# A fused attention and feed-forward kernel: v turned by VectorE blocks and transfers instead of TensorE, the substitution moved into PSUM, and a three-step pipeline in place of four

**Profile.** One profiled execution on the slowest core, in us unless ns is written; L12 is line 12 of the kernel. 1 busy time (PEld: TensorE's weight loads), 2 busy tenths in 40 slices (PEclk: granted clock), 3 DMA queues, 4 the chain that ended last, 5 costly groups with the idle time before them and its releaser, 6 DMA issues. The chain is left out here.

```text
span 3381.2 us, 116979 instructions
## 1 busy us (share of the span) xinstructions
PE 3202.0 (95%) x51008; PEld 2181.8 (65%) x51008; DVE 2463.0 (73%) x5802; ACT 1749.5 (52%) x3306; POOL 1094.8 (32%) x904
## 2 busy tenths in 40 slices
PE   6799999999999999999999999999999999879998
PEld 3466666666666666666666666666666666645554
DVE  6677777777777777777777777777777777645554
ACT  5455555555555555555555555555555555433332
POOL 1443443333343443333343443333343343200000
PEclk8899999999999999999999999999999999989999
DMA  5233233222333222222332223222232223200000
GB/s 144 57 53 64 47 51 52 44 63 52 53 53 68 44 50 53 58 49 52 52 68 51 46 49 62 51 49 50 53 68 53 48 47 52 56 33 25 19 19 19
DMA packets 757483, 175.67 MB, mean 52 GB/s; under 512 B 707568, under 2 KB 728432, under 8 KB 755824
## 3 DMA queue, kind: packets, MB, share of 16 engines
q1 hardware_dynamic: 756976, 168.19, 26.2%
HBM read 120.13 MB, written 39.58 MB: 47 GB/s over the span
## 5 line engine op out<-in xcount | busy, mean ns | idle before, releaser
L1257 PE MATMUL bank<-xT,w_sb 128*128 128x512 f32 x2048 | 1018.7, 621 | 9.9 <-PEq L506 5.2
L741 POOL TENSOR_TENSOR kq<-kq,product 128x510 f32<-128x510 f32 (+2 forms) x384 | 445.0, 1165 | 882.8 <-ACT kq L829 597.2
L1257 PEld LDWEIGHTS bank<-xT,w_sb 128*128 128x128 f32 x2048 | 349.5, 190 | 295.5 <-issue 251.7
L1042 DVE SCALAR_TENSOR_TENSOR kq<-bank,cw,kq 128x510 f32<-128x510 f32 (+2 forms) x384 | 286.7, 747 | 163.0 <-ACT kq L829 149.3
L729 POOL TENSOR_TENSOR dec_a<-gcrow,gcb 128x1024 f32<-128x1024 f32 x64 | 121.8, 1903 | 832.2 <-DMA gcb<-gcb_d 832.2
L1042 DVE SCALAR_TENSOR_TENSOR v_c<-bank,cw,v_c 128x510 f32<-128x510 f32 (+2 forms) x384 | 285.3, 743 | 9.0
L1060 DVE TENSOR_TENSOR x_un<-x_un,prod_un 128x15 f32<-128x15 f32 (+7 forms) x960 | 258.3, 269 | 32.9
L1056 DVE TENSOR_TENSOR prod_un<-a_un,x_un 128x15 f32<-128x15 f32 (+7 forms) x960 | 255.8, 266 | 30.1 <-DMA a_un<-a_d 3.2
L1285 PE MATMUL bank<-kq 64*64 64x128 f32 x4096 | 270.3, 271 | 4.4 <-DVE v_c L1042 2.1
L1389 PE MATMUL bank<-wo,u_sq 128*128 128x256 f32 x1024 | 260.9, 399 | 3.5 <-DVE u_sq L1125 3.5
L835 ACT ACTIVATE product<-bank,cw 128x512 f32<-128x512 f32 x384 | 246.7, 703 | 0.0
(11 more groups left out here) (170 smaller groups left out, 6004.7 us busy)
## 6 DMA issues: line engine op xcount, KB each, us to landing
xT<-xT_d SPq DMA_DIRECT2D x64, 512.0 KB, 3.8
gcrow<-gcrow_d SPq DMA_DIRECT2D x128, 256.0 KB, 4.5
a_d<-a_mat SPq DMA_DIRECT2D x256, 64.0 KB, 2.1
z_t<-z_d SPq DMA_DIRECT2D x256, 64.0 KB, 2.5
w_sb<-in_w_qkvz SPq DMA_DIRECT2D x8, 1024.0 KB, 5.9
x_un<-eye_un SPq DMA_DIRECT2D x64, 128.0 KB, 3.7
a_un<-a_d SPq DMA_DIRECT2D x64, 128.0 KB, 4.7
z_d<-t_un SPq DMA_DIRECT2D x64, 128.0 KB, 3.0
```

Source lines behind the costliest of these rows:

```text
L741: nc.gpsimd.tensor_tensor(t[:, :, d:SEQ], t[:, :, d:SEQ], prod[:, :, 0:SEQ - d], ALU.add).then_inc(tap_added[i], 1)
L1042: ins = nc.vector.scalar_tensor_tensor(t[:, :, d:SEQ], src[:, :, 0:SEQ - d], cw_two[m.grp % 2][:, w:w + 1], t[:, :, d:SEQ], ALU.mult, ALU.add)
L1257: ins = nc.tensor.matmul(bank[:, :], w_two[m.grp % 2][:, h, s * P:(s + 1) * P], xT[m.par][:, h, :], start=(h == 0), stop=(h == HT - 1))
```

**Timings so far.**

| what | value |
| --- | --- |
| time, median of 3 runs | 3383.96 us |
| the profiled execution's own time | 3383.12 us |
| its span in the profile | 3381.2 us |
| PE busy | 3202.0 us (95%) |
| DVE busy | 2463.0 us (73%) |
| ACT busy | 1749.5 us (52%) |
| POOL busy | 1094.8 us (32%) |
| DMA queue q1 | 756976 packets, 168.19 MB, 26.2% of 16 engines' span |

**Task.**

```python
q, k, v, z, b, a = projections of layernorm(x)      # q, k, v pass a causal convolution of 4 taps
g = -exp(A_log) * softplus(a + dt_bias); beta = sigmoid(b); q, k = l2norm(q) / 8, l2norm(k)
def step(S, (q_t, k_t, v_t, g_t, b_t)):              # S: 64 x 64 for each head
    S = S * exp(g_t)
    delta = (v_t - k_t @ S) * b_t
    S = S + outer(k_t, delta)
    return S, q_t @ S
o = o * rsqrt(mean(o * o) + eps) * norm_weight * sigmoid(z)
x = x + layernorm(o @ w_out.T)
x = x + layernorm((silu(h @ w_gate.T) * (h @ w_up.T)) @ w_down.T)   # h = layernorm(x)
```

**Change tried.**

- v is no longer transposed by TensorE (`v_tokens` goes). VectorE transposes 32 by 32 blocks of it (`turn_v`), and eight transfers put the blocks into their places (`v_turned`); `scale_v` then reads SBUF in place of PSUM.
- The substitution's unknowns lie in half of PSUM bank 5 (`x_ps`). ScalarE sets them to the identity and copies them out (`identity_in`, `keep_x`), where a transfer set them before.
- The first product of `residual` is written into PSUM in place, not to `rhs`.
- The pipeline spans three steps, not four, `xT` has one buffer, not two, and four PSUM banks are taken in a ring. All queues have new orders; those of TensorE and VectorE are cut below to the part after the joins.

```diff
-        xT = [sb(f"xT{i}", [P, HT, TB]) for i in range(2)]
+        xT = sb("xT", [P, HT, TB])
...
+        v_x = sb("v_x", [P, G, C])
...
-        DEPTH = 4
+        DEPTH = 3
...
+        def ring(m, place):
+
+            return banks[(18 * m.off + place) % 4]
...
+            x_ps = banks[5][:, 0:256].rearrange("u (i j) -> u i j", j=B)
...
-                    def identity_in(m):
-                        sp.dma_start(x_un[:, :, :], eye_un[:, :, :]).then_inc(x_un_in, 16)
...
+                    def v_turned(m):
+                        for h in range(2):
+                            for f in range(2):
+                                for t in range(2):
+                                    r, q = D * h + W2 * t, D * h + W2 * f
+                                    sp.dma_start(v_r[m.par][r:r + W2, :, W2 * f:W2 * f + W2], v_x[q:q + W2, :, W2 * t:W2 * t + W2]) \
+                                        .then_inc(v_f_in, 16)
...
+                            wait_for(sp, proj_full[5], s[1], 1, back=1)
                             load_x(s[1])
+                            wait_for(sp, qg_done[0], s[1], 1, back=1)
+                            load_gates(s[1])
+                        if s[2]:
+                            wait_for(sp, mats_done[0], s[2], 1)
+                            units_out(s[2])
+                            wait_for(sp, a_d_out, s[2], 64)
+                            units_in(s[2])
+                            wait_for(sp, vx_done[1], s[2], 1)
+                            v_turned(s[2])
+                            wait_for(sp, zt_done, s[2], 1)
+                            z_out(s[2])
+                            wait_for(sp, x_copied, s[2], 1)
+                            x_out(s[2])
+                            wait_for(sp, z_d_out, s[2], 16)
+                            z_back(s[2])
+                            wait_for(sp, x_d_out, s[2], 16)
+                            x_back(s[2])
...
+                    def identity_in(m):
+                        nc.scalar.copy(x_ps, eye_un[:, :, :]).then_inc(x_set, 1)
+
+                    def keep_x(m):
+                        nc.scalar.copy(x_un[:, :, :], x_ps).then_inc(x_copied, 1)
+
                     def turn_units(m):
-                        nc.scalar.copy(t_un[:, :, :], x_un[:, :, :].rearrange("u i j -> u j i")).then_inc(zt_done, 1)
+                        nc.scalar.copy(t_un[:, :, :], x_ps.rearrange("u i j -> u j i")).then_inc(zt_done, 1)
...
-                                x_un[:, j:j + 1, 0:wid].broadcast_to([P, rows, wid]), ALU.mult)))
-                            rest = x_un[:, j + 1:B, 0:wid]
+                                x_ps[:, j:j + 1, 0:wid].broadcast_to([P, rows, wid]), ALU.mult)))
+                            rest = x_ps[:, j + 1:B, 0:wid]
...
+                    def turn_v(m, a):
+                        ins = nc.vector.transpose(v_x[:, a * GP:(a + 1) * GP, :].rearrange("p g c -> p (g c)"), v_c[:, a, :])
+                        if a in vx_done:
+                            ins.then_inc(vx_done[a], 1)
...
-                    def scale_v(m, a, bank):
+                        ins = nc.vector.tensor_tensor(kt[m.par][:, g, :], bank[:, :].rearrange("p (g c) -> p g c", c=C), col(e_tail[:, g]).broadcast_to([P, GP, C]), ALU.mult)
+                        if a in kt_done:
+                            ins.then_inc(kt_done[a], 1)
+
+                    def scale_v(m, a):
                         g = slice(a * GP, (a + 1) * GP)
-                        ins = nc.vector.tensor_tensor(v_r[m.par][:, g, :], bank[:, :].rearrange("p (g c) -> p g c", c=C), col(br[:, g]).broadcast_to([P, GP, C]), ALU.mult)
+                        ins = nc.vector.tensor_tensor(v_r[m.par][:, g, :], v_r[m.par][:, a * GP:(a + 1) * GP, :], col(br[:, g]).broadcast_to([P, GP, C]), ALU.mult)
...
                     def residual(m, c):
-                        own.need(own.mark(nc.vector.tensor_tensor(
-                            rhs[:, :, :], banks[4][:, 0:256].rearrange("p (a j) -> p a j", j=C),
-                            col(b_eg[m.par][:, c:G:NCH]).broadcast_to(four), ALU.mult)))
-                        nc.vector.tensor_tensor(rhs[:, :, :], grp(v_r[m.par], c), rhs[:, :, :], ALU.subtract).then_inc(rhs_done[c], 1)
+                        ks = banks[4][:, 0:256].rearrange("p (a j) -> p a j", j=C)
+                        own.need(own.mark(nc.vector.tensor_tensor(ks, ks, col(b_eg[m.par][:, c:G:NCH]).broadcast_to(four), ALU.mult)))
...
-                    def v_tokens(m, a, bank):
-                        ins = tokens(v_c[:, :, :], a, bank)
-                        ins.then_inc(vtok_full[a], 1)
...
```

More of the change, by code:

```diff
@@ L176, in wait @@
                 eng.wait_ge(s, value)
-        x_T_in = [sem(f"x_T_in{i}") for i in range(2)]
+        x_T_in = sem("x_T_in")
         sp_gate = sem("sp_gate")
@@ L566, in gated_delta_sandwich @@
             abs_done = sem2("abs_done")
+            acc_done = {i: sem2(f"acc_done{i}") for i in (0, 1,)}
             cols_done = sem2("cols_done")
@@ L602, in gated_delta_sandwich @@
             tap_done = {i: sem2(f"tap_done{i}") for i in (0, 1, 2, 4, 5,)}
-            tap_prod = {i: sem2(f"tap_prod{i}") for i in (3, 4, 5,)}
+            tap_prod = {i: sem2(f"tap_prod{i}") for i in (1, 2, 3, 4, 5,)}
             usq_done = {i: sem2(f"usq_done{i}") for i in (0, 1,)}
+            v_f_in = sem2("v_f_in")
             var_log = {i: sem2(f"var_log{i}") for i in (0, 1,)}
             vr_done = {i: sem2(f"vr_done{i}") for i in (0,)}
-            vtok_full = {i: sem2(f"vtok_full{i}") for i in (0, 1,)}
+            vx_done = {i: sem2(f"vx_done{i}") for i in (1,)}
+            x_copied = sem2("x_copied")
             x_d_out = sem2("x_d_out")
             x_row_in = sem2("x_row_in")
-            x_un_in = sem2("x_un_in")
+            x_set = sem2("x_set")
             xtop_done = sem2("xtop_done")
@@ L613, in gated_delta_sandwich @@
             z16_full = sem2("z16_full")
-            z_clamped = {i: sem2(f"z_clamped{i}") for i in (1,)}
+            z_clamped = {i: sem2(f"z_clamped{i}") for i in (0, 1,)}
             z_d_out = sem2("z_d_out")
@@ new lines, in turn @@
+                        if s[2]:
+                            wait_for(pool, tap_done[2], s[2], 1)
+                            add_tap(s[2], 0, 1)
+                            wait_for(pool, tap_added[0], s[2], 1)
+                            wait_for(pool, tap_prod[1], s[2], 1)
+                            add_tap(s[2], 0, 2)
+                            wait_for(pool, tap_prod[3], s[2], 1)
+                            add_tap(s[2], 1, 1)
+                            wait_for(pool, tap_added[3], s[2], 1)
+                            wait_for(pool, tap_prod[4], s[2], 1)
+                            add_tap(s[2], 1, 2)
+                            mask(s[2])
+                            wait_for(pool, tap_prod[2], s[2], 1)
+                            add_tap(s[2], 0, 3)
+                            wait_for(pool, tap_added[4], s[2], 1)
+                            wait_for(pool, tap_prod[5], s[2], 1)
+                            add_tap(s[2], 1, 3)
+                            wait_for(pool, egrow_done, s[2], 1)
+                            wait_for(pool, tap_added[5], s[2], 1)
+                            scale_q(s[2], 1)
+                            wait_for(pool, cols_done, s[2], 1)
+                            scale_decays(s[2])
+                            clamp(s[2], 0)
+                            end_decays(s[2])
+                            scale_q(s[2], 0)
+                            clamp(s[2], 1)
@@ L791, in _ @@
+                        if s[1]:
+                            wait_for(pool, deca_done, s[1], 1, back=1)
+                            wait_for(pool, gc_in, s[1], 48)
+                            wait_for(pool, mats_done[0], s[1], 1, back=1)
+                            differences(s[1])
                     pipeline(pool, turn)
@@ L899, in log_var @@
                     def log_var(m, a, bank):
-                        if m.off == STEPS - 1 and a == 1:
+                        if m.off == STEPS - 1 and a == 0:
                             first_turned()
@@ L918, in turn @@
[L918 to L932, removed]
@@ L974, in turn @@
-                        if s[3]:
-                            wait_for(act, o_full[3], s[3], 1)
-                            square_o(s[3], 1)
-                        if s[1]:
-                            row_decays(s[1])
+                            wait_for(act, proj_full[4], s[1], 1)
+                            first_tap(s[1], 4, ring(s[1], 2))
+                            row_decays(s[1])
+                        if s[2]:
+                            square_q(s[2])
+                        if s[1]:
+                            wait_for(act, proj_full[5], s[1], 1)
+                            first_tap(s[1], 5, ring(s[1], 3))
@@ new lines, in turn @@
+                        if s[0]:
+                            wait_for(act, proj_full[1], s[0], 1)
```

(119 more changed lines are left out.)

351 lines of the change are left out of this document (79 added, 272 removed).

**Estimate beforehand.** TensorE was taken to bound the attention, busy 487.22 of 500 us. From 3384 us, 119 us for v's transposes came off and 45 us of added waits went on: 3310 us, range 3255 to 3385.

**Outcome.** The edit saved 2.8% of the run time.

The changed kernel took 3288.78 us (median of 4 runs, 3287.09 to 3302.33) beside 3387.41 us for the kernel before in the same runs: a ratio of 0.9718, 95% interval 0.9687 to 0.9749, or 98.6 us less. The span of the profiled execution fell from 3381.2 to 3285.4 us.

A forecast was written before the change was run, and what follows sets the result against it.

The forecast's parts named there:

- Products taken off count in full, 119 us: TensorE's queue: v's transposes removed, 0.93 us per 32 records, 128 such calls, give 119 us, or 1.86 us a step.
- one condition, that no new wait opens: TensorE's queue: a product taken off counts in full only as long as no new wait opens there.
- The waits for delta and for the residual, 45 us more: TensorE around the last solve and output: about 0.7 us more waiting a step, some 45 us over the attention.
- Work moved to VectorE stays off the path: VectorE: two block transposes a step, 0.70 us each, some 90 us; substitution steps should shorten in PSUM; busy near 80%.

**Why the prediction was right, and which of its steps were not.**

The forecast was 3310 us with a range of 3255 to 3385; 3288.8 was measured. Sign and size held. Two of its terms did not measure what they said, and that the sum came out near is in part luck: TensorE's time without work did grow by 42.0 us, close to the 45 us that were set down for waits, but 36.3 us of it were gaps that no term named; and a gain of the new order, at most 28 us, that no term named either stood against the losses.

**The main cause.** TensorE's queue bounds the attention (it was busy for 487 of 500 us before); 64 small products a step that transposed v left it, and the new order had other work for the places where they had hidden waits. It takes both. With the products left out of the old order, the kernel took 3426.8 us, 39 us more than before, since the outer join then waited 1.35 us a step for ScalarE's copy of the inner join. With the whole change, and 32 score products of twice the width made a second time in each step, it took 3360.3 us, 28 us less than before; these hold the queue 1.75 us a step where v's products held it 2.01. Without them, which is the change itself, it took 3288.8 us, 98.6 us less than before. The steps that nothing disturbs, which have one length to about 0.01 us, took 44.38 us before, 43.79 us with the scores made twice, and 42.04 us without: that last fall is 112 us in 64 steps.

The timelines show why the new order can use them. Before, the outer join stood behind the inner one with nothing but v's products between:

```profile
1537.67 1.98 PE L1382 MATMUL bank<-u_sq,ones 128*128 128x512 f32 x4
1539.59 1.20 PE L1314 MATMUL bank<-z_t,a_mat 32*32 32x32 f32 x64
1540.72 2.08 PE L1266 MATMUL bank<-masks,v_c 64*64 64x64 f32 x64
1542.73 1.20 PE L1323 MATMUL bank<-p,x_top 32*32 32x32 f32 x64
```

After, the scores of two sequences stand there, and two more in front of the inner join:

```profile
1514.99 1.88 PE L1412 MATMUL bank<-u_sq,ones 128*128 128x512 f32 x4
1516.71 3.60 PE L1291 MATMUL bank<-xT,w_sb 128*128 128x512 f32 x8
1520.14 1.89 PE L1419 MATMUL bank<-wo,u_sq 128*128 128x256 f32 x8
...
1526.91 1.94 PE L1316 MATMUL bank<-kq 64*64 64x128 f32 x32
1528.80 1.20 PE L1344 MATMUL bank<-z_t,a_mat 32*32 32x32 f32 x64
1529.93 1.96 PE L1316 MATMUL bank<-kq 64*64 64x128 f32 x32
1531.82 1.20 PE L1353 MATMUL bank<-p,x_top 32*32 32x32 f32 x64
```

Which part of the change makes room for this, the order of the queues, the three-step pipeline or the ring of banks, was not tried apart.

**Products taken off count in full, 119 us: right in size, wrong as a rule.** The forecast made one condition, that no new wait opens, and took it as met for this term. In the new order it nearly was: the score products made twice, with 1.75 us of queue a step, counted 112 us in undisturbed steps; v's own products were not put back there. In the old order, v's products were themselves what kept a wait shut. Without them, but with the last scores moved into their place and VectorE's transpose for the outer join put forward, the old order reached only 3352.4 us, 34 us less than before, with 1.1 us a step in new waits.

**The waits for delta and for the residual, 45 us more: the wrong step.** The forecast expected 0.7 us a step, from the last output that follows the last solve directly and from substitution that stands ahead of the residuals. The first wait is there, 35.4 us, but the residual's wait fell from 72.6 to 35.2 us, and with 9.5 us for the state the three come to 80.1 us: 7.5 us more, not 45. Why the residual's wait fell was not tried.

**What stood in its place: TensorE waited for its instructions.** Disturbed steps took back 61 us, by gaps of up to 2.7 us inside the outer join in 18 steps, 36.3 us, and by projections at the lower clock behind the join. No step of the forecast had this. With the gate rows loaded in full only once (one partition in 64 after that, and a plain copy in place of their exponential), the gaps fell to 2.0 us, the clock was back at 1.00 and the kernel took 3223.9 us. With v's transfers cut to a sixteenth instead, they stayed (41.2 us) and the time was 3284.8 us. So it is the gate rows' load, which the new order issues while TensorE runs through its densest products, that opens the gaps. That it does so by holding up the transfers of TensorE's instructions is read from the trace, which leaves little room for another cause: in all 18 steps the join goes on 2.2 to 2.7 us after such a transfer has started, and in 15 of them that transfer started in the last 0.6 us of the load. The queue of these transfers lost 32 of its 406 packets as 4096 products with their weight loads left TensorE. Which stage of the transfers holds them up was not tried.

**Work moved to VectorE stays off the path: it fits what was measured.** The two block transposes took 702 ns each and 89.8 us in all, as forecast from 697 ns. The substitution paid for them: with its unknowns in PSUM, its products fell from 266 to 199 ns and its subtractions from 269 to 213 ns on average, and the subtraction over 55 elements from 675 to 223 ns. The typical subtraction did not get shorter (median 209 and 216 ns); the longest fell from 1165 to 233 ns. VectorE's busy time went from 2463.0 to 2422.2 us, and TensorE's waits for its residual and state came to 44.7 us, after 72.6 us for the residual alone before. The change without the transposes was not tried. The Trainium skill, "SBUF — State Buffer", section "Who interferes with whom", says that a VectorE instruction with two inputs in SBUF contends with a GpSimd instruction that reads SBUF, and that one with at most one such input does not, outside its two-port modes; the fall agrees with that.

**What the forecast left out: the new order itself, at most 28 us.** With the scores made twice the change was 28 us faster than the kernel before, of which up to 17 us may be that the work put back was lighter than v's products (an estimate: 2.01 less 1.75 us, in 64 steps). The timelines point to neighbouring large products. A projection with a small product behind it holds the queue for 1.91 us; two in a row, and a third product behind them as large, hold it for 3.43 us (1516.71 to 1520.14). The sums of squares, followed by a projection, hold it 1.72 instead of 1.92 us. That makes 0.59 us a step, as much as lies between the undisturbed steps of 44.38 and 43.79 us. But the lighter work is in that difference too, and against it the new order's undisturbed step waits 1.23 us (0.53, 0.55 and 0.15) where the old one's waited 1.03 us, so the agreement proves nothing; it was not tried by itself.

**What to carry to other kernels.**

Before work is taken off the engine that bounds a kernel, read what follows it in the queue and on whom that would wait: here it cost 39 us to take 64 small products a step out of one order, and brought 72 us to take a nearly equal load out of another. Ask as well which transfers an order places beside the densest run of small products; here a bulk load there held up the engine's instructions, and the profile showed it as "issue" in the middle of a group. When a wait is filled with other work, check what else waited behind that work, since the wait may only change its owner.

**What was not expected of the hardware.**

Short waits cost twice. In the kernel with v's products left out of the old order, a wait of 1.35 us in the run of small products was followed in 34 of the 58 steps between 200 and 2800 us by a projection of 3.2 to 3.8 us in place of 1.98, at 1.2 GHz for much or all of it, while the wait of 1.02 us for the residual in the same steps, with a projection close before it and another close behind, was not. In the changed kernel 13 of the 18 gaps in the outer join were followed by such projections, of 2.7 to 3.8 us, and so were three joins without a gap. In both kernels every projection that was found at the lower clock in this stretch stands close behind the outer join, at the end of the dense stage of small products.
